# Projecting the values with float32 products of whole operands in place of split float32r terms

### Which function is being tuned?

```python
xn = _layernorm(x, axis=-1)
q = jnp.einsum('hkd,bsd->bhsk', q_w, X)      # X is xn; 16 heads of 16
k = jnp.einsum('hkd,bsd->bhsk', k_w, X)
v = jnp.einsum('hkd,bsd->bhsk', v_w, X)
scores = jnp.einsum('bhqk,bhsk->bhqs', q, k) * scale      # causal mask follows
attn = jax.nn.softmax(scores, axis=-1)
attn_out = jnp.einsum('bhqs,bhsk->bhqk', attn, v)
# output: x + projection of attn_out + channel mix of xn
```

### What does the change do?

The two value slots of a batch no longer multiply float32r terms. They multiply the unrounded `x_cols` with the weight as float32, one product for each of the two chunks and each half, four in a slot. The slot waits for the copies into `x_cols` (`drained["xT", c]`) in place of the split. The weight's first term is now written through a float32 view, so that it is not rounded. The two pad columns at the start of `x_cols` shift the columns by 2.

```diff
-                nc.scalar.mul(w[:, 0, :, :], probs[:, n // 2, n % 2, :].rearrange("p (c d) -> p c d", c=CH),
+                nc.scalar.mul((w[:, 0, :, :].bitcast(f32) if name == "v" else w[:, 0, :, :]), probs[:, n // 2, n % 2, :].rearrange("p (c d) -> p c d", c=CH),
                               0.5 if name == "fv" else 1.0).then_inc(weights_hi, 1)
...
                 if kind == "v":
-                    ins = tokens(dst, m, xs, weight["v"])
+                    if m == 0:
+                        for c in range(CH):
+                            pe.wait_ge(drained["xT", c], p + 1)
+                    wv = weight["v"].bitcast(f32)
+                    for i in range(2):
+                        at = (2 * m + i) * P + 2
+                        ins = products(dst[:, i * D:(i + 1) * D], [(x_cols[:, c, at:at + P], wv[:, 0, c, :]) for c in range(CH)])
```

### What did one profiled run look like?

The page is one execution under the profiler, slowest core; times in us unless marked ns, Lnnn a source line. Parts: engine busy times, 40 slices in busy tenths (PEclk is TensorE's granted clock), DMA queues, the critical chain, the costliest instruction groups (busy, mean ns, idle before and its releaser), DMA issues. The chain is left out here.

```text
span 1737.0 us, 39153 instructions
## 1 busy us (share of the span) xinstructions
PE 1672.2 (96%) x13440; PEld 1116.2 (64%) x13440; DVE 1394.0 (80%) x5260; ACT 1098.4 (63%) x1480; POOL 1039.5 (60%) x1582
## 2 busy tenths in 40 slices
PE   3899999999999999999999999999999999999986
PEld 3566666666666666666666666666666666666644
DVE  4778888888888888888888888888888888888872
ACT  3366666666666666666666666666666666666643
POOL 6566566556665656666656656655756655656531
PEclk9999999999999999999999999999999999999997
DMA  3322333322333322333331333331233331233300
GB/s 116 91 59 70 78 99 99 99 62 64 74 99 99 99 72 53 86 87 99 99 82 53 77 87 98 99 92 52 69 85 99 98 99 54 72 75 99 86 14 25
DMA packets 75268, 139.69 MB, mean 80 GB/s; under 512 B 16704, under 2 KB 49600, under 8 KB 75072
## 3 DMA queue, kind: packets, MB, share of 16 engines
q1 hardware_dynamic: 75072, 137.20, 30.6%
HBM read 18.61 MB, written 16.78 MB: 20 GB/s over the span
## 5 line engine op out<-in xcount | busy, mean ns | idle before, releaser
L564 DVE CUSTOM_DVE_ANT_0 top<-top,causal 128x512 f32<-128x512 f32 (+3 forms) x2048 | 949.7, 521 | 279.1 <-PE top L637 271.9
L468 ACT ACTIVATE probs<-score 128x1024 f32<-128x1024 f32 x640 | 659.5, 1030 | 262.3 <-PE score L654 240.1
L377 POOL TENSOR_SCALAR_AFFINE_SELECT probs<-probs 128x256 f32<-128x256 f32 (+1 forms) x896 | 398.2, 458 | 611.8 <-ACT probs L468 609.6
L637 PE MATMUL top<-k_stack,q_stack 63*128 63x512 f32 (+3 forms) x2048 | 373.7, 376 | 18.4 <-DVE maxes L564 13.8
L677 PE MATMUL attn<-probs,v_ones 128*17 128x512 f32 (+3 forms) x4096 | 331.2, 442 | 0.9 <-POOL probs L377 0.9
L637 PEld LDWEIGHTS top<-k_stack,q_stack 63*128 63x128 f32 x2048 | 184.6, 185 | 207.1 <-issue 92.3
L654 PE MATMUL score<-q_stack,k_stack 64*128 64x512 f32 (+3 forms) x2048 | 296.5, 324 | 5.1 <-ACT probs L468 5.1
L564 DVE DVE_READ_ACCUMULATOR2_ANT maxes<- 128x1 f32 x2048 | 292.1, 143 | 0.0
L654 PEld LDWEIGHTS score<-q_stack,k_stack 64*128 64x128 f32 x2048 | 189.7, 187 | 14.3 <-ACT probs L468 6.6
L677 PEld LDWEIGHTS attn<-probs,v_ones 128*17 128x17 f32 x4096 | 93.1, 97 | 91.7 <-issue 55.0
L605 PE MATMUL bank<-xs,w_q 128*128 128x512 f32 x384 | 110.2, 424 | 10.6 <-POOL xs L337 9.1
(11 more groups left out here) (76 smaller groups left out, 2060.2 us busy)
## 6 DMA issues: line engine op xcount, KB each, us to landing
q_stack<-split_a SPq DMA_DIRECT2D x192, 256.0 KB, 4.4
k_stack<-split_b SPq DMA_DIRECT2D x192, 256.0 KB, 6.1
x_in<-x SPq DMA_DIRECT2D x32, 512.0 KB, 3.8
out<-total SPq DMA_DIRECT2D x32, 512.0 KB, 2.9
q_stack<-shifts SPq DMA_DIRECT2D x512, 2.0 KB
probs<-wq_t SPq DMA_DIRECT2D x1, 256.0 KB, 4.1
probs<-wk_t SPq DMA_DIRECT2D x1, 256.0 KB, 4.3
probs<-wv_t SPq DMA_DIRECT2D x1, 256.0 KB, 5.8
```

Source lines behind the costliest of these rows:

```text
L377: ins = nc.gpsimd.affine_select(out=view, in_=view, compare_op=ALU.is_ge, fill=0.0, base=0, pattern=[[0, view.shape[1]], [1, P]], channel_ ...
L468: nc.scalar.activation(probs[:, (NS * b + j) % NPB, :, :], score[:, :, :], ACT.Exp).then_inc(exp_done, 1)
L564: ins = nc.vector.tensor_tensor_reduce(out=part, in0=part, in1=causal[:, SEQ - keys:SEQ], scale=1.0, scalar=LOWEST, op0=ALU.add, op1=ALU.m ...
L637: ins = nc.tensor.matmul(top[u][:, at:at + keys], qs[rows_of, at_pair, tile * P:(tile + 1) * P], ks[rows_of, at_pair, 0:keys], start=True, ...
```

### What were the times without the change?

| what | before |
|---|---|
| median of 3 runs | 1736.62 us (1736.48 to 1740.29) |
| the profiled execution's own time | 1738.75 us |
| its span in the trace | 1737.0 us |
| granted TensorE clock, mean | 0.99 |
| TensorE products busy | 1672.2 us (96%), 13440 records |
| TensorE weight loads busy (overlap the products) | 1116.2 us (64%) |
| VectorE busy | 1394.0 us (80%) |
| ScalarE busy | 1098.4 us (63%) |
| GpSimd busy | 1039.5 us (60%) |

### What did the forecast say?

The prediction took TensorE to set the pace for part of a batch and VectorE for the rest. One paying slot a batch added 32 x 0.17 = 5.4 us to about 1737 us, giving 1742 us, range 1737 to 1749 us.

### Faster or slower?

The kernel now needs 0.71% more time.

The changed kernel takes 1750.72 us (median of 6 runs, 1745.79 to 1752.30); the kernel before, run beside it, takes 1737.10 us. The ratio is 1.0071, with a 95% interval of 1.0053 to 1.0088: some 0.7% slower, about 12 us (the two medians stand 13.6 us apart). The prediction was 1742 us with 1749 us as the upper end.

A forecast was written before the change was run, and what follows sets the result against it.

The forecast's parts named there:

- the length of a slot: Value slots on TensorE: each, now 1.60 us, gets longer by 0.12 to 0.28 us, likeliest 0.17 us.
- The rate: Float32 records in a value slot: 0.84 ns a column, from attention products, so 8 records of 256 columns take 1.72 us.
- The start-up: Value slot on TensorE: some 0.1 us added to the new slot's 1.72 us, estimated from the lots of attention products.
- likeliest case: Each value slot on TensorE gets 0.17 us longer.
- upper end for the slot: New value slot on TensorE: up to 1.88 us, 0.28 us longer than the old one.
- sum of 32 turns: Whole kernel: 32 x 0.17 = 5.4 us added, from the second value slot of each batch.
- Only one slot pays: Slot 0's added time goes into TensorE's 0.36 us wait for VectorE; behind slot 1 it moves everything.
- The way to the other side: Value slots: float32 records run tighter or VectorE's queue absorbs slot 1; time stays about 1737 us; within 0.3% had 0.4.

### Why was the prediction wrong in its size and right in its mechanism?

**What happened, in short.** The kernel handles 32 sequences, one in each turn of a pipeline, and a turn has two value slots, in which TensorE makes the values of 256 tokens each. Each float32 value slot holds TensorE for 1.93 us where the float32r slot held it for 1.61 us, although it makes a third as many products: a float32 product is two records that start 0.217 us apart for 256 columns, a float32r product one of 0.118 us. That longer slot is the main cause of the loss. Of the two slots in a turn, the first hides its extra 0.32 us behind VectorE, which is still reading the PSUM buffer that TensorE needs next, and the second lengthens the turn: 51.73 to 52.07 us on the mean of 29 turns, 9.7 of the 11.6 us between the two profiled executions. With the first slot alone changed, the kernel took 1736.2 us, ratio 0.9995 (0.9982 to 1.0007); with the second alone it took 1752.8 us, ratio 1.0068 (1.0041 to 1.0094), against 1.0071 (1.0053 to 1.0088) for both.

**The step that failed: the length of a slot.** The prediction said that a slot grows by 0.12 to 0.28 us, most likely 0.17 us. It measured 0.32 us. The rate was right: it took 0.84 ns a column from the means of the float32 attention products, 1.72 us for eight records, and the records of the slot start 0.217 us apart, 1.73 us for eight. The start-up was wrong. The prediction compared this bare sum of records with the 1.60 us of the old slot, which is measured from start to start and so already held a start-up: twelve records at 0.118 us are 1.42 us, and 0.19 us is what the slot takes beyond its records. The new slot has the same overhead, 1.93 - 1.73 = 0.20 us. It cancels in the difference only if it stands on both sides; the prediction named some 0.1 us "of start-up", on the new side alone, and its likeliest case holds half of that. Its upper end for the slot, 1.88 us, is not 1.72 + 0.1 = 1.82 us either: it holds 0.16 us without a source, and is still under 1.93 us. The old rows could have shown the fixed part: dividing the slot's 1.60 us by its columns gave 0.52 ns a column, where the spacing of records inside the slot gives 0.46. With 0.32 us, the prediction's sum of 32 turns is 10.2 us, 1747 us.

The Trainium skill, in "Perfetto Trace Analysis", Engine Utilization, gives TensorE's full output rate as 307.2 G elements a second and halves it for one of its float32 modes. As an estimate from that figure, 128 partitions and 256 columns take 0.107 us, and 0.213 us at half the rate, if one takes that mode for the records of this case, which the page does not say; the trace's 0.217 us is 2% above it. The Trainium skill, in "FP8 and Floating Point Precision", TensorE Precision Notes, says that a true float32 product takes four passes through the array; four times the 0.107 us of that estimate is 0.43 us, and here the trace agrees with two records of 0.217 us, 0.43 us, for a product of 256 columns.

**Only one slot pays: right, with more room than it read.** Behind the first slot TensorE makes the maxima product, whose two halves fill the two buffers out of which VectorE reads the maxima of the scores. The prediction said that TensorE comes there 0.36 us before VectorE has read the second buffer out, and that the extra time goes into that wait. From that slot to the following lot of attention products the trace shows 2.83 us before and after, with the maxima product behind it cut from 1.05 to 0.74 us. The 0.36 us was read to the start of VectorE's last short operation on the buffer; the product's second half starts only 0.05 us after that operation's end, so the wait was 0.55 us, and 0.23 us of it are left. That the wait is VectorE's queue was shown by making that queue shorter. With two of VectorE's operations a turn (the mix for the gate) cut from 512 to 32 columns, the kernel with float32r slots took 1711.3 us and a turn of 50.84 us, and the one with float32 slots 1726.7 us and 51.41 us: there the change costs 0.57 us a turn in place of 0.32, because the first slot has next to nothing to hide behind.

**The way to the other side: did not happen.** The prediction thought it possible that full-width float32 records run tighter than the attention's, or that VectorE also absorbs the second slot. The records start 0.217 us apart, 0.85 ns a column, no tighter than the 0.84 ns of the attention's, and behind the second slot the maxima product takes 0.50 us in both kernels, without a wait.

**What the sum left out.** The prediction counted the second slot of 32 batches and nothing for the fill of the pipeline, the first turns, in which part of the work is not there yet. Before the first full turn, the profiled executions differ by 1.5 us, at a granted clock of 0.95 against 0.96 in that stretch. In the fill the first batch's two slots follow each other with no maxima between them, so both pay there: from their first start to the start of what follows it is 4.29 us (35.19 to 39.48) in place of 3.64 us (34.77 to 38.41), with the same wait of 0.68 us for ScalarE in both. Of the other 0.9 us, 0.42 us is lost before the first value slot starts, so it is not the slots' doing; how much of the rest is the granted clock was not separated. The granted clock also moves the totals: at a mean of 0.992 over the execution, the changed kernel took 1745.8 and 1746.6 us, and eight executions of the kernel before, run beside the experiments, 1734.7 to 1736.9 us, 1735.8 us on the mean. That is 10.4 us at the same clock, against 10.2 us of the sum with the right slot length. The other four executions of the changed kernel had 0.986 to 0.989 and took 1750.3 to 1752.3 us, and the median falls among them; so the step from 1747 us to the measured 1750.7 us, past the range's 1749 us, goes with the clock that the executions happened to get. That the change itself lowers the clock is not shown.

**TensorE's busy share says little here.** It was 96% before and after. The Trainium skill, in "Perfetto Trace Analysis", Identifying the Most-Contended Engine, warns that the busy share of products is no good measure of how close a kernel is to the engine's limit. This case agrees, for a reason that the rows show: the first record of the maxima product is 0.50 us long and covers nearly all of the 0.55 us for which the second waits, and with two VectorE operations a turn shortened the same TensorE work ended 26 us earlier.

### What carries over to other kernels?

Count what an engine is held for, not products: a float32 product here costs 0.43 us for 256 columns, 3.7 times a float32r product, so replacing three by one loses. When a measured slot is set against an estimated one, split the measured one into spacing of records and fixed overhead first, and give both sides the overhead. Then ask for each place in the turn what ends last behind it: the same 0.32 us was free behind the first value slot of a turn and cost its full length behind the second.

### What did the runs show of the hardware that was not expected?

A value slot on TensorE takes about 0.2 us beyond the spacing of its records, in either type: 0.20 us for eight float32 records, 0.19 us for twelve float32r records, from the first start to the start of what follows. About half lies behind the first record and half behind the last; the cause was not looked into.

The mean granted clock of an execution differed among executions of one kernel, and the time with it: the changed kernel took 1745.8 and 1746.6 us at 0.992, and 1750.3 to 1752.3 us at 0.986 to 0.989. The kernel with the second slot alone changed took 1744.4 and 1744.6 us at 0.992, and 1752.4 to 1754.4 us at 0.986 or 0.987; in its profiled execution the first 126 us ran at a mean granted clock of 0.93 and the last 116 us at 0.86, where the kernel before had 0.96 and 0.89. In the profiled executions the steady turns run at 1.00, the 2.4 GHz level, so the length of a turn is the cleaner measure of such a change than the total. Where the clock fell in the executions without a trace is not shown.
